# First self-attention of a two-layer decoder: the residual add moved from VectorE to a product with the identity on TensorE and a copy on ScalarE

**Profile.** How to read it: one execution, slowest core, us unless ns; L and a number is a source line. 1 busy time by engine, 2 the same in 40 slices (tenths; PEclk the granted TensorE clock), 3 DMA queues, 4 the chain that set the end, 5 groups by cost and what they waited for, 6 DMA issues and landing times.

```text
span 869.7 us, 14164 instructions
## 1 busy us (share of the span) xinstructions
PE 768.0 (88%) x4576; PEld 514.2 (59%) x4576; DVE 681.7 (78%) x1336; ACT 473.4 (54%) x836; POOL 260.3 (30%) x242
## 2 busy tenths in 40 slices
PE   5978876678999999899999799999799899899985
PEld 3656655435555556555555545677467677567874
DVE  5999999569898989999986746975599998634566
ACT  1111112228787888787886439561589888322222
POOL 0534606443364580004400064621000100000045
PEclk7999999879999999999999999999999999999998
DMA  7310101531222225001110410031652122000340
GB/s 256 129 48 1 48 1 48 193 124 46 72 83 94 76 64 163 28 32 36 39 29 2 145 49 0 1 96 51 208 174 65 57 62 71 1 1 1 97 129 31
DMA packets 50397, 62.05 MB, mean 71 GB/s; under 512 B 4886, under 2 KB 42186, under 8 KB 50088
## 3 DMA queue, kind: packets, MB, share of 16 engines
q1 hardware_dynamic: 49288, 60.04, 21.1%
q0 software_dynamic: 768, 1.34, 0.4%
q10 hardware_dynamic: 288, 0.00, 0.0%
HBM read 39.05 MB, written 19.95 MB: 68 GB/s over the span
## 4 chain that ended last, share of the span: by engine, by line
PE 65%; DVE 21%; ACT 7%; issue 5%; POOL 2%; DMA 1%; POOLq 0%; ACTq 0%; DVEq 0%
PE psum L586 42%; PE psum L802 17%; DVE R L251 4%; DVE R L1524 4%; DVE R L259 4%; PE psum L829 3%; ACT R L1115 3%; ACT R L1232 2%; PE psum L1022 1%; ACT xT_s L1115 1%; DVE R L1559 1%; DVE stats L1489 1%; POOL slot_in L2110 1%; DVE work L1554 1%; PE psum L747 1%
## 5 line engine op out<-in xcount | busy, mean ns | idle before, releaser
L1232 ACT ACTIVATE R<-R,negm 128x1024 f32<-128x1024 f32 (+4 forms) x256 | 211.9, 852 | 25.8 <-DVE negm L1596 12.5
L802 PE MATMUL psum<-ident_s,R 128*128 128x128 f32 x1344 | 192.0, 275 | 22.7 <-ACT R L1115 13.7
L1115 ACT ACTIVATE R<-psum 128x512 f32<-128x512 f32 (+3 forms) x281 | 144.2, 518 | 101.4 <-PE psum L586 53.5
L802 PEld LDWEIGHTS psum<-ident_s,R 128*128 128x128 f32 x1344 | 153.6, 141 | 70.8 <-ACT R L1232 33.4
L1609 DVE COPY R<-psum 128x512 f32<-128x512 f32 (+1 forms) x192 | 122.7, 639 | 3.4 <-PE psum L802 3.2
L586 PE MATMUL psum<-qks 96*128 96x512 bf16 (+3 forms) x384 | 115.2, 356 | 1.6 <-DVE negm L1599 0.9
L2042 POOL COPY vst<-R 128x128 f32<-128x128 f32 (+2 forms) x64 | 18.3, 288 | 288.0 <-PE psum L586 223.2
L1599 DVE CUSTOM_DVE_ANT_0 R<-psum,R 128x1024 f32<-128x1024 f32 x64 | 77.9, 1220 | 20.3 <-issue 11.7
L586 PE MATMUL psum<-R,vst 128*32 128x512 f32 (+3 forms) x896 | 92.0, 496 | 0.0
L586 PEld LDWEIGHTS psum<-qks 96*128 96x128 bf16 x384 | 32.4, 98 | 57.2 <-DVE negm L1599 51.7
L586 PE MATMUL psum<-R,ident_s 128*128 128x256 f32 x256 | 58.7, 389 | 8.2 <-DVEq L1485 8.0
(11 more groups left out here) (288 smaller groups left out, 1306.0 us busy)
## 6 DMA issues: line engine op xcount, KB each, us to landing
qks<-q_parts SPq DMA_DIRECT2D x64, 96.0 KB
qks<-k_parts SPq DMA_DIRECT2D x32, 192.0 KB
R<-in_W SPq DMA_DIRECT2D x2, 2048.0 KB, 8.2
qks<-k_parts SPq DMA_DIRECT2D x32, 96.0 KB
q_parts<-R SPq DMA_DIRECT2D x7, 384.0 KB, 3.1
R<-in_ctxT SPq DMA_DIRECT2D x1, 2048.0 KB, 9.4
R<-in_attn_mask SPq DMA_DIRECT2D x1, 2048.0 KB, 8.6
q_parts<-R SPq DMA_DIRECT2D x7, 256.0 KB, 3.4
```

What stands on the lines that cost most here:

```text
L802: m = pe.transpose(ps[bank][:, k * P:k * P + P], prob_of(p, j)[:, (k0 + k) * P:(k0 + k) * P + P], ident[:])
L1115: return act.activation(o, i, ACT.Copy)
L1232: act.activation(prob_of(p, j)[:, 0:w], tneg[j % 4][:, 0:w], ACT.Exp, bias=negm[:, j % 4:j % 4 + 1], scale=-1.0).then_inc(sg("exped"), 1)
```

**Old kernel.**

- median of 3 runs: 872.09 us (871.25 to 872.1)
- the profiled execution: 871.78 us, span 869.7 us
- TensorE matmul busy: 768.0 us, 88%
- VectorE busy: 681.7 us, 78%
- ScalarE busy: 473.4 us, 54%
- GpSimd busy: 260.3 us, 30%
- share of the chain that ended last: TensorE 65%, VectorE 21%, ScalarE 7%, issue 5%

**Task.**

```python
qkv = (jnp.einsum('bsd,de->bse', x, W_qkv) + b_qkv).reshape(B, S, NUM_HEADS, 3 * D_K)
q, k, v = (qkv[..., :D_K], qkv[..., D_K:2 * D_K], qkv[..., 2 * D_K:])
scores = jnp.einsum('bshd,bsgd->bshg', q, k) / np.sqrt(D_K)
attn = jax.nn.softmax(scores, axis=-1)
context = jnp.einsum('bshg,bsgd->bshd', attn, v).reshape(B, S, NUM_HEADS * D_K)
return jnp.einsum('bsd,de->bse', context, W_out) + b_out
...
x = layernorm(x + attention)     # in words: the add and the normalization behind it
```

**Patch.** TensorE adds the rows `X` to the projected tile with one more product, of the identity with `X`, in the same accumulation. ScalarE copies the sum from PSUM to `X` and counts `added0`. VectorE waits for `added0` and begins with the moments. On ScalarE the copy stands ahead of the two copies of the cross attention's values and, for tile 6, behind the two query copies (`q0_in`).

```diff
@@ TensorE, mixed_projected(i)
                 for c in range(KC):
                     mm(ps[6][:, 0:D], attT[:, i % 2, c, :], wout0[:, c, :], c == 0, False)
+                mm(ps[6][:, 0:D], ident[:], X[:, i, :], False, False)
                 mm(ps[6][:, 0:D], ones_rows, bias_rows[:, 3 * D:4 * D], False, True).then_inc(sg("y0"), 1)
@@ ScalarE
+            def rows_added(i):
+                act.wait_ge(sg("y0"), i + 1)
+                copy(X[:, i, :], ps[6][:, 0:D]).then_inc(sg("added0"), 1)
@@
                 if i == 7:
                     q0_in(0)
                     q0_in(1)
+                if i >= 1:
+                    rows_added(i - 1)
                 for s in range(2):
                     tile = 2 * i + s
@@
             turned_att(act, copy, NT - 1, "0")
+            rows_added(NT - 1)
             for n in range(4):
@@ VectorE
                 if i >= 1:
-                    residual(i - 1, 0, ps[6][:, 0:D], sg("y0"), i, "0")
+                    dve.wait_ge(sg("added0"), i)
+                    moments(i - 1)
                     ln_step(0, i - 1)
@@
             mask_tile(dve, link, 0, 2)
-            residual(NT - 1, 0, ps[6][:, 0:D], sg("y0"), NT, "0")
+            dve.wait_ge(sg("added0"), NT)
+            moments(NT - 1)
             ln_step(0, NT - 1)
```

**Forecast.** VectorE was taken to bound the first attention up to about 149 us, then the chain runs over TensorE. The terms -3.4 + 0.9 + 0.15 gave -2.4 us, so 869.7 us, range 868.0 to 872.3.

**Effect.** Faster: a run takes 0.58% less time than it did.

The changed kernel took 867.22 us (median of 5 runs, 863.6 to 873.38) against 872.09 us before (5 runs, 871.25 to 874.01). The ratio is 0.9942, 95% interval 0.9915 to 0.9969: 0.6% faster, 4.9 us between the medians, beyond the lower end of the forecast range. The profiled execution took 869.65 us, 2.1 us less than the one before (871.78 us). The changed kernel scatters over 10 us here, the kernel before over 3 us.

A forecast was written before the change was run, and what follows sets the result against it.

The forecast's parts named there:

- The copy in time for VectorE: First attention, projected tile: the sum should be in X by about 80.9 us, ahead of 81.30, so VectorE should not wait.
- 3.4 us in the loop: Loop over the tiles: residual add, link and signal leave VectorE's chain in six tiles, 0.57 us each, 3.4 us gained.
- 0.45 us for the product in the first TensorE stretch: Chain through projection, query and value products: one identity product adds 0.45 us if the clock rises equally far from the start.
- 0.45 us in the second stretch: TensorE's chain again after the last tile: its one identity product costs 0.45 us, 0.9 together with the first stretch.
- 0.15 us for the copy ahead of the value copies: ScalarE at tile 6: the added copy delays the engine by perhaps 0.15 us.
- The seventh and eighth add save nothing: Last tiles: the seventh saves nothing, VectorE waits 7.39 us for GpSimd there; the eighth lies beside TensorE's second stretch.
- The rival, GpSimd's overlap behind the last tile: Work behind last tile: two more stretches, about 1.9 us each, plus half-clock products give back 4.7 us, 874.4; slower 0.09.

**Why the forecast had the direction right and the size wrong.**

**The forecast, in a few words.** 3.4 us gained in the loop over the tiles, 0.9 us lost to two identity products, 0.15 us to a ScalarE copy: 2.4 us less, 869.7 us, with 868.0 as the lower end. Measured: 867.22 us against 872.09, 4.9 us less.

**The steps that failed.** The term of 3.4 us for the loop was too small: the loop became 4.8 us shorter, because the forecast left every other VectorE instruction at its length while the shift changed which of them GpSimd blocks. And the assumption that TensorE's clock rises at the same distance from the start of the first TensorE stretch did not hold: the stretch became 0.55 us shorter where 0.45 us more were forecast.

**The cause of the outcome.** The VectorE time taken from the loop is the source of the gain: the kernel before with nothing but its add left out took 867.81 us against 872.81. The loop returns more than it was relieved of, because VectorE and GpSimd block each other and the shift changes where they meet: with the add alone left out, 2.7 us of VectorE time, it became 4.4 us shorter. In the first traces of the two kernels the gain runs so, from VectorE's first product on: 4.8 us at the scaling of tile 6, 5.4 us behind the first TensorE stretch, 3.5 us at the last tile, where GpSimd's masks take 1.8 us back, and 3.0 us where the scores of the next attention start, behind one more identity product. The two executions were 2.1 us apart. The medians were 4.9 us apart, and 4.5 us in a longer series (868.32 against 872.81 us). What the medians have beyond the 3.0 us is not assigned; a trace in which the masks came later had 9.3 us at the scores.

**The copy in time for VectorE: right.** The claim was that ScalarE has the sum in X before VectorE asks. In the tile looked at it was there at 78.8 us, 1.8 us early. Of the six tiles that count, VectorE waited for it at one, 0.22 us.

**3.4 us in the loop: too small.** From the first product to the scaling of tile 6 the loop got 4.8 us shorter (136.70 to 131.88 us). The six adds with their links make the 3.4 us as forecast. The rest are instructions of VectorE that changed their length. In the kernel before, 60 to 76 us, timeline:

```profile
64.14 1.27 POOL L1936 TENSOR_TENSOR R<-R,cs 128x512 f32<-128x512 f32 x1
64.21 5.47 DVE L251 TENSOR_TENSOR R<-R 128x4096 f32<-128x4096 f32 x1
65.48 5.34 POOL L1939 TENSOR_TENSOR work<-work,R 128x512 f32<-128x512 f32 x1
```

The product starts 0.07 us behind a GpSimd instruction and takes 5.47 instead of 4.42 us; GpSimd's next one starts inside the product and takes 5.34 instead of 1.27 us. In the changed kernel:

```profile
59.65 5.04 POOL L1944 TENSOR_TENSOR work<-R,cs 128x512 f32<-128x512 f32 x1 [0.37 <-ACT R L1116]
...
64.28 4.70 DVE L251 TENSOR_TENSOR R<-R 128x4096 f32<-128x4096 f32 x1
64.77 5.33 POOL L1946 TENSOR_TENSOR R<-R,cs 128x512 f32<-128x512 f32 x1
```

VectorE now comes 0.5 us ahead of that GpSimd instruction (L1936, here L1946), and the one before it ends 0.4 us into the product, which is 0.28 us over 4.42. The Trainium skill, in "SBUF — State Buffer", section "SBUF: two separate sides", says that the port pair of VectorE and GpSimd is an exclusive lock taken for a whole instruction, with the other engine blocked, when VectorE has two SBUF inputs and the GpSimd instruction reads SBUF. The rows agree: 4.42 us alone, 5.47 when GpSimd was first, and GpSimd 1.27 against 5.34 when VectorE was first. Summed over the seven products (L251) behind the first, VectorE saves 1.1 us this way, on balance: one became 0.6 us longer (4.42 to 5.03). It saves 0.8 us more on the small one-input instruction behind the variance of tile 3, which took 0.17 us where GpSimd was idle, in the kernel before and then in the changed one:

```profile
100.67 1.21 DVE L1503 TENSOR_SCALAR small<-mv 128x4 f32<-128x4 f32 x1
```

```profile
99.10 0.44 DVE L1511 TENSOR_SCALAR small<-mv 128x4 f32<-128x4 f32 x1
```

3.4 + 1.1 + 0.8 less 0.5 of new idle time is 4.8 us. Against a second trace of the kernel before it was 5.8 us. The kernel before with its add left out meets GpSimd as the changed one does: the product that took 5.47 us took 4.55, and the last one 4.56 instead of 5.48 us.

**0.45 us for the product in the first TensorE stretch: wrong in sign.** I took the clock to rise at the same distance from the start. It rose earlier. Windows of the kernel before, TensorE alone (stretch, us, busy, granted clock, DMA); the chain's stretch begins at 150.67 us:

```profile
144.00:149.00 5.00, 1.02 (x6) 0.98 0.00 0
...
153.00:155.00 2.00, 2.00 (x3) 0.50 0.00 0
155.00:157.00 2.00, 2.00 (x5) 0.84 0.00 0
```

And of the changed kernel, where it begins at 146.42 us:

```profile
139.00:144.70 5.70, 3.09 (x15) 1.00 0.00 0
...
146.40:148.40 2.00, 1.98 (x5) 0.50 0.04 8
148.40:150.40 2.00, 2.00 (x7) 0.74 0.00 0
150.40:152.40 2.00, 2.00 (x6) 1.00 0.00 0
```

Both begin at the lower level; the higher one (0.84 and 0.74 are mixed windows) comes some 5 us behind the start before and some 3 us behind it after. The stretch took 8.26 to 8.54 us in the four traces with the product, 8.64 us in the changed kernel with the product left out, and 8.86 to 9.41 us in the four traces of the kernel before and its variants. Over the whole stretch the granted clock was 0.72 before and 0.82 after:

```profile
150.67:159.53 8.86, 8.86 (x22) 0.72 0.06 19
```

```profile
146.42:154.73 8.31, 8.31 (x24) 0.82 0.09 34
```

Length times clock, an estimate of the stretch at the full clock, gives 6.4 us before and 6.8 us after, and 6.4 and 6.8 to 6.9 us in the other traces without and with the product. So the price of the product, 0.45 us, was right; the time at the lower level was what moved. TensorE had done more work shortly before (3.09 us of 5.7 against 1.02 us of 5). That this is why the clock rose earlier is only argued.

**0.45 us in the second stretch: right.** Against before it grew by 0.51 us (10.75 to 11.26) at nearly the same granted clock (0.75 and 0.76). With the product left out of the changed kernel it took 9.70 us, 1.56 us less, but at a granted clock of 0.83:

```profile
177.61:188.36 10.75, 10.75 (x23) 0.75 0.46 156
```

```profile
174.64:185.90 11.26, 11.26 (x25) 0.76 0.44 149
```

```profile
174.21:183.91 9.70, 9.70 (x23) 0.83 0.47 158
```

Length times clock is 8.1, 8.6 and 8.1 us: the product is worth 0.4 to 0.5 us, and the other 1.1 us are the clock. The clock moves as much among kernels without the product (10.75 us at 0.75 before, 9.94 us at 0.81 before with the add left out), so no run shows that the product delays its rise.

**0.15 us for the copy ahead of the value copies: nothing.** The forecast let the new copy delay those behind it; the ScalarE copy behind the last value products starts 0.3 us behind TensorE's first stretch both before and after.

**The seventh and eighth add save nothing: right.** VectorE waited for GpSimd behind the seventh (7.39 us before, 4.74 us after), and TensorE's second stretch, on the chain in both profiled executions, covers the eighth.

**The rival, GpSimd's overlap behind the last tile: the right mechanism, with one direction missing.** The forecast had it only as a way to lose: GpSimd's mask work stretches VectorE's instructions between the query chunks and the scaling of the last tile. In the profiled execution it did lose: 11.0 us became 12.8. With GpSimd's masks held apart from that work, 7.1 us are left in the kernel before, which shows the overlap to be the cause, and as much in the changed one. But the work can also slip past the masks: in one trace of the changed kernel they started 10.5 us behind the issue of their DMA instead of 8.4 us, the last tile was scaled 5.9 us earlier, and that execution took 864.5 us. Of 18 executions of the changed kernel seven lay between 863.6 and 865.7 us and the others between 867.2 and 873.4; of 43 of the kernel before none lay below 870.7. It would fit that the seven are the ones that slip past, but only one of them has a trace, and the changed kernel with the masks held apart, where nothing is left to slip past, still lay between 866.1 and 873.0 us. That the masks decide the time of a whole execution is not shown.

**What stays open.** Why the mask's DMA landed 8.3 to 8.6 us after its issue in seven traces and 10.4 and 10.2 us after it in two, both of the changed kernel (one of them with the masks held apart). What sets when TensorE's clock rises in the two stretches. How the medians divide: the traces of the changed kernel give 3.0 and 3.1 us (mask early) and 9.3 us (mask late) at the start of the next attention's scores, against the first trace of before, and up to 1.9 us of it are lost behind (674.1 us of rest before, 674.3 to 676.0 us after), of which 1.4 us between two traces is the granted clock of the last stage. The 4.9 us lie between; the shares were not measured.

**What to carry to other kernels.**

When time is taken from an engine whose instructions are blocked by another engine's, the gain is not the time taken: list for each long instruction what the other engine runs at its start, and give the range the width of those meetings. Look at every point where a DMA's landing releases GpSimd beside VectorE work on the chain; work with two SBUF inputs is stretched there, and a landing 2 us later went with a last tile 6 us earlier in one trace here. Moving an add into an accumulation on an engine with gaps paid here: each of the two products on the chain cost 0.4 to 0.5 us at the full clock, and the copy out was in place before it was asked for, but for 0.22 us at one tile. Before a change of length in a TensorE stretch is put down to the work in it, multiply the length by the granted clock: 1.56 us between two stretches here held 0.4 to 0.5 us of work.

**What the runs showed of the hardware that was not expected.**

VectorE instructions with two SBUF inputs and 512 columns took 0.69 us alone and up to 2.82 us beside GpSimd's mask work. A one-input reduction of 4096 columns took 4.42 us with GpSimd instructions inside it, which kept their 1.26 us: only some forms block. A one-input instruction of 128x4 took 0.17 us with GpSimd idle and 1.21 us beside a GpSimd instruction of 1.26 us that had started 0.08 us before it. A stretch of the same TensorE work took 9.57 to 11.01 us as its granted clock went from 0.84 to 0.73. One 2 MB load took 8.3 us from issue to landing in one trace and 10.4 us in another of the same kernel.
